# GpSimd's gathers and sends in the stages of layer 0's experts, in pairs behind waits for those experts

## The edit

`gather` takes the experts it is to fetch, and is called four times for two each, at q 5, 9, 13 and 18 instead of once for eight at q 5. Before each call stands `pace(n)`, a wait of POOL on `y0_ready`: pair 0 waits until layer 0's expert 0 of the present stage has been saved by DVE, pair 1 for expert 1, pair 2 for expert 2, pair 3 for expert 3. The four calls of `send_rows` keep their places; the second waits for expert 4, the third for expert 5, the fourth for expert 6, the first for none. In stages without layer 0's experts (6 and 7) `pace` does nothing. The first gather of all (batch 0, stage -2) stays one of eight.

```diff
-            def gather(m):
+            def gather(m, some):
                 pool.wait_ge(rowof_ready, m + 1)
                 settle(pool)
-                for e in range(E):
+                for e in some:
                     nc.gpsimd.indirect_dma_start(
                         out=xg[:, e, :], out_offset=None, in_=scratch["tokens"].ap(),
                         in_offset=bass.IndirectOffsetOnAxis(ap=row_of[:, e:e + 1], axis=0)
...
+                def pace(n):
+
+                    if it.ffn:
+                        pool.wait_ge(y0_ready, E * nn + n)
+
                 work = {q: [] for q in range(Q + 1)}
                 if it.ffn and not it.attn:
-                    work[0].append(lambda: gather(0))
+                    work[0].append(lambda: gather(0, range(E)))
                 if it.attn:
                     work[4].append(spread_1)
                 if it.ffn_next:
-                    work[5].append(lambda: gather(nn + 1))
+                    for n in range(E // 2):
+                        work[(5, 9, 13, 18)[n]] += [lambda n=n: pace(n + 1),
+                                                    lambda n=n: gather(nn + 1, range(2 * n, 2 * n + 2))]
                 if it.attn:
                     work[10].append(bias_1)
                     work[17].append(q_features)
                 if it.route:
                     for n in range(NT):
+                        if n:
+                            work[21 + 2 * n].append(lambda n=n: pace((5, 5, 6, 7)[n]))
                         work[21 + 2 * n].append(lambda n=n: send_rows(n))
```

## The program it belongs to

```python
# layer 0
h = layernorm(x) * (1 + ca) + sa;  x = x + ga * softmax_attention(h)
h = layernorm(x) * (1 + cb) + sb
probs = softmax(h @ gate_w.T)                  # per token, over 8 experts
g, m = top_k(probs.transpose(0, 2, 1), 128)    # each expert picks 128 of 512 tokens
xin = h[batch_idx, m]                          # gather, per batch and expert
out.at[batch_idx, m].add(g * (gelu(xin @ w1) @ w2));  x = x + gb * out
# layer 1
h = layernorm(x) * (1 + ca) + sa;  x = x + ga * linear_attention(h)   # elu + 1 features
h = layernorm(x) * (1 + cb) + sb
top2 of softmax(h @ gate_W); out = 0.5 * gelu(h @ shared_W + b) + sum of 2 experts
x = x + gb * (layernorm(out) * gamma + beta)
```

## Baseline

| | us |
|---|---|
| median of 3 runs (range) | 1227.03 (1226.36 to 1229.6) |
| the profiled execution, its own time | 1232.33 |
| its span, first to last instruction | 1230.7 |
| busy: PE, DVE, ACT, POOL | 1016.2, 760.8, 590.8, 447.9 |
| mean granted TensorE clock | 0.892 |

### One profiled run, no edit

The page is one execution under the profiler, slowest core; times in us unless marked ns, Lnnn a source line. Parts: engine busy times, 40 slices in busy tenths (PEclk is TensorE's granted clock), DMA queues, the critical chain, the costliest instruction groups (busy, mean ns, idle before and its releaser), DMA issues.

```text
span 1230.7 us, 21656 instructions
## 1 busy us (share of the span) xinstructions
PE 1016.2 (83%) x6352; PEld 655.6 (53%) x6352; DVE 760.8 (62%) x1940; ACT 590.8 (48%) x1257; POOL 447.9 (36%) x631
## 2 busy tenths in 40 slices
PE   4699999999999999941788887887878788887992
PEld 3132333332333333321777777776777778787771
DVE  3668887877888788870667464444545555454562
ACT  1057676766677767721234241423414364454551
POOL 4030414131313131212244344543543336545673
PEclk9579999999999999975989788888989879897996
DMA  4442516060605153306000000100000112112332
GB/s 132 135 136 56 169 32 185 17 191 12 190 20 180 57 153 129 101 9 264 18 18 19 18 19 18 31 18 22 17 18 18 36 34 57 48 48 89 111 99 68
DMA packets 57727, 92.14 MB, mean 75 GB/s; under 512 B 9658, under 2 KB 41576, under 8 KB 56982
## 3 DMA queue, kind: packets, MB, share of 16 engines
q1 hardware_dynamic: 46806, 59.09, 16.7%
q0 software_dynamic: 10816, 31.84, 7.3%
HBM read 50.02 MB, written 41.29 MB: 74 GB/s over the span
## 4 chain that ended last, share of the span: by engine, by line
PE 31%; DVE 6%; another core or an unknown queue 6%; issue 5%; ACT 3%; POOL 2%; DMA 1%; DVEq 0%; ACTq 0%; POOLq 0%; SPq 0%
PE a L2158 5%; PE a L2147 5%; PE tb L1971 4%; PE a L1963 4%; PE a L1981 3%; PE b_ L1937 2%; PE c L1937 2%; DMA xg<-tokens_dram,row_of 1%; PE b_ L1932 1%; ACT weights L1544 1%; PE tb L2139 1%; PE b_ L2025 1%; POOL xg L1300 1%; ACT L1495 1%
## 5 line engine op out<-in xcount | busy, mean ns | idle before, releaser
L634 DVE TENSOR_REDUCE nmax<-ps_s 128x1 f32<-128x512 f32 x512 | 324.5, 683 | 84.4 <-PE ps_s L799 83.2
L528 ACT ACTIVATE p_ring<-ps_t 128x512 f32<-128x512 f32 x512 | 287.0, 597 | 138.3 <-PE ps_t L810 134.7
L821 PE MATMUL ps_av<-p_ring,v_ext 128*32 128x512 f32 x1024 | 137.9, 612 | 0.0
L1313 POOL DMA_INDIRECT back_dram<-weights,target x78 | 87.4, 1121 | 98.6 <-DVE weights L1881 78.2
L799 PE MATMUL ps_s<-weights 72*128 72x512 bf16 x256 | 107.4, 423 | 18.9 <-DMA weights<-q_parts_dram 15.5
L1544 ACT ACTIVATE weights<-a,wtile 128x128 f32<-128x128 f32 x312 | 89.2, 372 | 65.2 <-PE a L2147 58.1
L1451 ACT ACTIVATE hid<-a 128x512 f32<-128x512 f32 x64 | 38.2, 597 | 170.6 <-PE a L1963 109.1
L2147 PE MATMUL a<-hTt,wtile 128*128 128x128 f32 x624 | 91.6, 294 | 18.2 <-issue 12.6
L2158 PE MATMUL a<-wtile,weights 128*128 128x128 f32 x624 | 91.1, 293 | 14.8 <-ACT weights L1544 9.0
L810 PE MATMUL ps_t<-weights 75*128 75x512 bf16 x256 | 101.0, 394 | 2.8 <-ACT p_ring L528 1.7
L810 PE MATMUL ps_t<-q_stack,k_stack 75*128 75x512 bf16 x256 | 96.7, 382 | 3.9 <-ACT p_ring L528 2.0
(11 more groups left out here) (280 smaller groups left out, 1690.6 us busy)
## 6 DMA issues: line engine op xcount, KB each, us to landing
rows_dram<-wmod POOLq DMA_DIRECT2D x8, 2340.0 KB
q_parts_dram<-q_parts SPq DMA_DIRECT2D x40, 128.0 KB, 2.3
xt<-rows_dram SPq DMA_DIRECT2D x78, 65.0 KB
weights<-k_parts_dram SPq DMA_DIRECT2D x16, 288.0 KB
weights<-q_parts_dram SPq DMA_DIRECT2D x16, 288.0 KB
k_stack<-k_parts_dram SPq DMA_DIRECT2D x16, 288.0 KB
q_stack<-q_parts_dram SPq DMA_DIRECT2D x16, 288.0 KB
wall<-in_wall SPq DMA_DIRECT2D x1, 4112.0 KB, 20.4
```

The lines of the kernel that those rows point to most:

```text
L528: nc.scalar.activation(probs[:, u % RING, :], ps_t[u % TBANKS][:], ACT.Exp, scale=HD ** -0.5).then_inc(exp_done, 1)
L634: nc.vector.tensor_reduce(nmax[:, js, n:n + 1], ps_s[u % SBANKS][:], AX.X, ALU.max, negate=True).then_inc(max_done, 1)
L821: last = nc.tensor.matmul(ps_av[32 * g:32 * (g + 1), :], v_ext[par][:, t, HG * j + g, :], probs[:, (HG * k + g) % RING, :], start=(t == 0) ...
L1313: nc.gpsimd.indirect_dma_start(out=scratch["back"].ap(), out_offset=bass.IndirectOffsetOnAxis(ap=target[j % YT][:, 0:1], axis=0), in_=yt[j ...
```

## Expected

PE's signals, late behind POOL's batches of eight indirect DMAs, were taken to bound layer 0's experts (56 us of waits no instruction ends). 14.4 + 2.9 + 5.8 = 23.1 us, from 1227.0 to 1204 us; range 1194 to 1218.

## On the chip

New time over old: 0.9761, so faster.

| | kernel before | changed kernel |
|---|---|---|
| median, us | 1226.69 (4 runs, 1225.69 to 1229.6) | 1198.32 (4 runs, 1196.44 to 1200.31) |
| ratio | 1 | 0.9761, 95% interval 0.9732 to 0.9790 |
| profiled execution, us | 1232.33, granted clock 0.892 | 1196.44, granted clock 0.909 |

28.4 us faster, 25.8 to 32.9 by the interval; 23.1 were forecast. The experiments ran later, on chip 4 (for the pair above no chip is on record), where the kernel before takes 1215.5 us. There the changed kernel took 1197.4, a ratio of 0.9821 (0.9767 to 0.9875); two of its six times lay at 1182 and 1186, the others at 1197 to 1201. By the ratio that is 22 us gained, by the medians 18. The first expectations give absolute times that go by the first pair, so only their differences count.

The account below looks back on a forecast made before the run.

Parts of the forecast that it names:

- The pattern: POOL's indirect DMAs: eight gathers become runs of 4 + 2 + 2, eight sends 6 + 2, stage -2's gathers six in one run.
- The count: Behind a run of indirect DMAs, PE's signals wait until about 1.45 us times the number of DMAs after the first.
- Gathers, 2.4 us a stage: Gathers of stages -1 to 4: `q_exp` follows at 833.9 in place of 836.36, 2.4 us times six stages, 14.4 us.
- stage -2, 2.9: Gathers of stage -2: six in one run, last release at 8.7 us in place of 11.66, 2.9 us gained.
- Sends, 5.8 us: Sends of stages 1 to 4: `den`, `att` and PE's stand-still end 1.45 us earlier with six in the run, 5.8 us.
- Added waits, nothing: Eight waits a stage on POOL and their register instructions cost nothing; 1.1 us of cover before `spread_2`.
- How much shorter stand-stills give back: PE's clock: part of each stretch ran at 1.2 GHz; the gain from shorter stand-stills was left out of the sum.
- A: Rival, 17%: at gathers and sends the lateness goes altogether, 51 us gained, 1176 us.
- B: Rival, 10%: DVE and POOL shut one another out, or all eight still go in one run; time stays at 1227.
- C: Rival, 7%: blocked time is kept and moved, a single pair holding up PE's signals for 2.9 us; 11 us slower, 1238.

## Looking back

### Why the prediction was right, and where it was off

*The pattern.* Eight as 4 + 2 + 2 and as 6 + 2, and six and two in stage -2: as forecast, because the waits of the first pairs were met before POOL came to them. Shown by the rows after.

*The count.* The last late release of a run came mostly where 1.45 us a DMA puts it: 11.4 to 11.7 us after the first DMA for eight, 8.6 to 8.9 for six, about 6 for four. The prediction's list of releases is more regular than the trace: in the kernel before `den` of stage 1 came at 10.76, `hid` of stage 5 at 10.86 and `y` of stage -1 at 10.88, on no multiple of 1.45. So the count is a good guide to when a run is over, and less so to a signal within it.

*Gathers, 2.4 us a stage, and stage -2, 2.9.* `q_exp` came 2.66 us earlier in stage 3. From the first gather of stage -2 to that of stage -1 it takes 29.5 us in place of 33.6, 4.1 less. Alone they gave 22 us for 17.3; by the interval, 16 to 28.

*Sends, 5.8 us.* Between the two profiles of the result `den` moved as forecast, 6.25 us over stages 1 to 4. Alone the sends gave 4.6 us, 1 to 8 by the interval. The size fits, its reason less well: `den` at 10.1 is one of the places where a signal may pass in a run of eight, and on chip 4 it passed at 8.55 with the sends still eight in a row. What six instead of eight surely brings forward is `hid`, and that bought nothing in the stages 2 to 4. So this term's agreement is in part luck, and what the 4.6 us are made of isn't shown.

*Added waits, nothing.* The change adds seven waits of `pace` a stage, and three more of `gather` for the row numbers, where the prediction counts eight. The price held: `spread_2` waits 1.43 us for `mv_f`, where 1.1 us of cover was reckoned. That this cover is thin was shown when the last three pairs ran as six: 1.26 us late.

*The weak step: "How much shorter stand-stills give back can't be read off, so it is in the range, not in the sum."* A first price stood in the earlier trace rows: stage 3's stretch, 23.19 us at 0.85, has 3.5 us more at the lower level than stage 4's, 21.60 at 0.92, and is 1.59 us longer: 0.45 us for each, if nothing else tells the two stretches apart. The runs gave 0.41 to 0.48, and it is no small term. Between the two profiles the time at the lower clock in stages 0 to 4 fell by 25.9 us; at 0.44 us each, the middle of the price above, that is 11 of the 22 us these stages gained. This is an estimate: the runs show the price, but no run of before with the clock held. If it is right, the terms of the sum, which were read from rows at either clock, had part of the clock in them without saying so, and the 5 us over the sum are no independent remainder. That the sum came so near is then in part luck.

*The rivals.* A was no outcome of this change, but spacing the sends brings it about: `den` at once. B as the cause of the late signals is out, since a computing GpSimd holds none up; as a lock between DVE and GpSimd it exists, and it ate gain where `bias_1` slid beside `prob` and `above`. C is out: pairs by themselves held up nothing.

### What to carry to other kernels

Where a wait has no releaser in the profile, look for a run of GpSimd's indirect DMAs beside it and count them: split such a run by events that come late enough to space it, since a wait that is already met splits nothing. Before spacing a run, see what GpSimd then does later, and which DVE instruction stands beside that. Price a stand-still of PE by the rows at the lower clock behind it as well as by its own length; here filling it with spare matmuls into a free bank was worth 20 us, spacing the sends 16 and 23.

### What the runs showed that was not expected

The hold-up goes by the number of indirect DMAs alone: 64 rows or 128, 256 bytes or 512, the last signal of a batch of eight comes 11.5 us after its first. Eight plain DMAs of the same queue took 4.41 us and held up none. The Trainium skill, SBUF — State Buffer, section "Who interferes with whom", says, of the engines' ports to SBUF, that PE and ACT never wait on anyone. No run here shows that a port is what holds the signals up, so these rows don't speak against it; but ACT is held up all the same, because PE's signals come late: `hid` starts 4.92 us after PE's `hidden0` has ended. And 1.6 us without a matmul ahead of `values` can cost more than the wait: the 6 us behind it ran at 0.50 in one profile (the stage took 47.5 us at 0.89), while in the second profile of the same program PE stood still there for 1.66 us and went on at full clock (6 us at 1.00, 55 matmuls; the stage took 44.3 us at 0.96). What decides between the two was not found.
